# Edge attention on one core: the order and route of three groups of loads, and softmax keys laid out through DRAM

### What is the reference?

```python
def _edge_attention(xn, edge_index, ef, ew, Wq, bq, Wk, bk, Wv, bv, We, be, Wo, bo):
    q = (xn @ Wq + bq).reshape(n, H, DH)            # k and v likewise
    src, dst = (edge_index[0], edge_index[1])
    ep = ef @ We + be
    scores = jnp.einsum('ehd,ehd->eh', q[dst], k[src] + ep[:, None, :]) * scale
    scores = scores * ew[:, None]
    m = jax.ops.segment_max(scores, dst, num_segments=n)
    ex = jnp.exp(scores - m[dst])
    s = jax.ops.segment_sum(ex, dst, num_segments=n)
    attn = ex / s[dst]
    out = jax.ops.segment_sum(attn[:, :, None] * v[src], dst, num_segments=n)
    return out.reshape(n, D) @ Wo + bo

# _L0_gnn_ref
xn = _layernorm(x, ln1_g, ln1_b)
x = x + alpha * _edge_attention(xn, ...)
xn = _layernorm(x, ln2_g, ln2_b)
x = x + beta * (jax.nn.gelu(xn @ W1 + b1, approximate=False) @ W2 + b2)
...
# _L0_ffn_ref: each token through the top 2 of 8 experts, outputs summed
# the whole: x is 6250 x 256, 100,000 edges sorted by dst, 64 edge features, 8 heads of 32
x = x + _L0_gnn_ref(_layernorm(x, axis=-1), edge_attr_64, edge_weight, edge_index, ...)
x = x + _L0_ffn_ref(_layernorm(x, axis=-1)[None], ...)[0]
```

### What does the change do?

Three things are done. In the front stage the late two of x's four parts are issued by ScalarE instead of by SyncE behind the weights. In the same stage the keys are written to a new array in DRAM once VectorE has made them and read back by 16 copies, one for each chunk, each spread over 8 partitions, as soon as the first 27 windows of x have been normalised (the copies land where x was); the score stage drops its 13 batches of key copies, transposes and evictions and the small copy between partitions. In the gather stage the first eight loads of v are issued ahead of the dense stages' weights, and the loop of loads starts at the second lap.

```diff
--- before.py
+++ after.py
@@ -142,20 +142,15 @@
 
         @block.sync
         def _(sp):
-            def load_x(n):
+            for n in range(2):
                 part = slice(*PARTS[n])
                 sp.dma_start(xs[:, part, :], x_w[:, part, :]).then_inc(x_in[n], 16)
-
-            load_x(0)
-            load_x(1)
             with nc.allow_non_contiguous_dma(reason="two short vectors"):
                 sp.dma_start(g1[:], a.ln1_g.rearrange("o (c p) -> p (o c)", p=P)).then_inc(w_in, 16)
                 sp.dma_start(b1[:], a.ln1_b.rearrange("o (c p) -> p (o c)", p=P)).then_inc(w_in, 16)
             sp.dma_start(wqkv[:], a.wqkv.rearrange("(c p) n -> p c n", p=P)).then_inc(w_in, 16)
             sp.dma_start(bqkv[:], bcast(a.bqkv, [P, 3 * D])).then_inc(w_in, 16)
             sp.dma_start(be[:], bcast(a.be, [P, DH])).then_inc(w_in, 16)
-            load_x(2)
-            load_x(3)
             sp.dma_start(last_i[:], bcast(a.last_dst, [P, EDGE_TILES])).then_inc(loaded, 16)
             with sp.Fori(0, WINDOWS // 2) as i:
                 for u in range(2):
@@ -207,8 +202,19 @@
             pool.dma_start(g.first_key[:].bitcast(i32), bcast(a.groups_d[2:3, :], [P, GCOLS * P])).then_inc(rows_in, 16)
             pool.wait_ge(laid, 1)
             pool.dma_start(a.rel_d.rearrange("o (c p e) -> p (o c) e", p=P, e=P), relb_g[:]).then_inc(rows_out, 16)
-            pool.wait_ge(rows_out, 112)
-            pool.wait_ge(rows_in, 80)
+            pool.wait_ge(laid, 2)
+            pool.dma_start(a.key_d.rearrange("o (c p e) -> p (o c) e", p=P, e=P), key_g).then_inc(rows_out, 16)
+            pool.wait_ge(rows_out, 128)
+
+            pool.wait_ge(xn_ready, CHUNK // D + 1)
+            nc.gpsimd.memset(g.gap[0:HEADS, 0:1], -5.0).then_inc(consts, 1)
+            in_chunks = a.key_d[0:1, 0:CHUNKS * CHUNK].rearrange("o (c e) -> (o c) e", c=CHUNKS)
+            pool.dma_start(g.gap[0:HEADS, 1:], bcast(in_chunks[0:1, :], [HEADS, CHUNK])).then_inc(rows_in, 16)
+            for c in range(1, CHUNKS):
+                keys = a.key_d[0:1, c * CHUNK - 1:(c + 1) * CHUNK]
+                pool.dma_start(g.gap[c * HEADS:(c + 1) * HEADS, :], bcast(keys, [HEADS, CHUNK + 1])).then_inc(rows_in, 16)
+            pool.wait_ge(consts, 11)
+            pool.wait_ge(rows_in, 80 + 16 * CHUNKS)
 
         @block.vector
         def _(dve):
@@ -439,6 +445,9 @@
                         norm(w + 2, u)
 
             early, late = slice(0, FIRST), slice(FIRST, WINDOWS)
+            for n in range(2, len(PARTS)):
+                part = slice(*PARTS[n])
+                act.dma_start(xs[:, part, :], x_w[:, part, :]).then_inc(x_in[n], 16)
             act.sem_inc(xT_ready, 2)
             root(early, 1)
             root(early, 2)
@@ -568,11 +577,8 @@
         k_free, ef_free = t.sem("sc_k_free"), t.sem("sc_ef_free")
         ep_used, q_used, q_ready = t.sem("sc_ep_used"), t.sem("sc_q_used"), t.sem("sc_q_ready")
         spread, far_ready, hot_ready = t.sem("sc_spread"), t.sem("sc_far"), t.sem("sc_hot")
-        keys_in, consts, cleared = t.sem("sc_keys_in"), t.sem("sc_consts"), t.sem("sc_cleared")
-        keys_laid, keys_turned, keys_copied = t.sem("sc_keys_laid"), t.sem("sc_keys_turned"), t.sem("sc_keys_copied")
+        consts, cleared = t.sem("sc_consts"), t.sem("sc_cleared")
         gap_cut = t.sem("sc_gap_cut")
-        key_rows = t.sb("key_rows", [P, 2, 4 * P])
-        KEY_BATCHES = CHUNK_STEPS // 4
         KEYS_A_TRIP = CHUNK // TRIPS
         staged, w_in = t.sem("sc_staged"), t.sem("sc_w_in")
         block = ctx.enter_context(nc.Block())
@@ -592,7 +598,7 @@
                     sp.dma_start(ef[rows, p, s // 2, :],
                                  ef_t[bass.ds(tile, 1), :, :].rearrange("o d e -> (o d) e")).then_inc(ef_in[p], 16)
 
-            sp.wait_ge(cleared, 2)
+            sp.wait_ge(cleared, 1)
             for s in range(2):
                 sp.dma_start(we[s * ED:(s + 1) * ED, s * DH:(s + 1) * DH], a.We).then_inc(w_in, 16)
             def load_trips(first, end):
@@ -607,7 +613,6 @@
         def _(pool):
             nc.gpsimd.memset(we[:], 0.0).then_inc(cleared, 1)
             nc.gpsimd.memset(ones_b[:], 1.0).then_inc(consts, 1)
-            nc.gpsimd.memset(g.gap[0:HEADS, 0:1], -5.0).then_inc(cleared, 1)
             nc.gpsimd.memset(one_p[:], 1.0).then_inc(consts, 1)
             nc.gpsimd.iota(minus_p[:], [[0, 1]], base=0, channel_multiplier=-1,
                            allow_small_or_imprecise_dtypes=True).then_inc(consts, 1)
@@ -677,13 +682,6 @@
                 nc.vector.tensor_tensor(trip_scores, trip_scores, bcast(trip_ew, [P, BODY * UNIT, HEADS]),
                                         ALU.mult)
 
-            keys = g.rel[:, 0:STEPS].rearrange("p (c j) -> p j c", c=CHUNKS)
-            for b in range(KEY_BATCHES):
-                if b >= 2:
-                    dve.wait_ge(keys_turned, b - 1)
-                nc.vector.tensor_copy(key_rows[:, b % 2, :].rearrange("p (j c h) -> p j c h", j=4, h=HEADS),
-                                      bcast(keys[:, 4 * b:4 * b + 4, :][:, :, :, None], [P, 4, CHUNKS, HEADS])).then_inc(keys_laid, 1)
-            dve.wait_ge(keys_in, 16)
             add_edges(0, 0, 0)
             times_q(0, 0)
             with dve.Fori(0, TRIPS - 1) as i:
@@ -725,12 +723,6 @@
 
             for n in range(BODY):
                 nc.scalar.copy(stage[:, n, :], g.src[:, n * UNIT:(n + 1) * UNIT]).then_inc(staged, 1)
-            for b in range(KEY_BATCHES):
-                act.wait_ge(keys_turned, b + 1)
-                nc.scalar.copy(g.gap[:, 1 + b * 512:1 + (b + 1) * 512], spread_ps[b % 2][:]).then_inc(keys_copied, 1)
-            act.wait_ge(keys_copied, KEY_BATCHES)
-            act.wait_ge(cleared, 2)
-            act.dma_start(g.gap[HEADS:P, 0:1], g.gap[0:P - HEADS, CHUNK:CHUNK + 1]).then_inc(keys_in, 16)
             act.wait_ge(consts, 3)
             select(0, 0)
             with act.Fori(0, TRIPS - 1) as i:
@@ -779,15 +771,6 @@
             pe.sem_inc(ef_free, BODY)
             pe.sem_inc(far_ready, 2)
             pe.sem_inc(q_ready, 2)
-            for b in range(KEY_BATCHES):
-                pe.wait_ge(keys_laid, b + 1)
-                if b >= 2:
-                    pe.wait_ge(keys_copied, b - 1)
-                for j in range(4):
-                    last = nc.tensor.transpose(spread_ps[b % 2][:, j * P:(j + 1) * P],
-                                               key_rows[:, b % 2, j * P:(j + 1) * P], g.ident[:])
-                last.then_inc(keys_turned, 1)
-            pe.wait_ge(keys_copied, KEY_BATCHES)
             pe.wait_ge(w_in, 32)
             pe.wait_ge(consts, 3)
             spread_rows(0, 0, 0)
@@ -977,6 +960,15 @@
 
         @block.sync
         def _(sp):
+            def load_rows(j, r):
+
+                base = base_of(mybir.EngineType.SP, j)
+
+                sp.wait_ge(summed, j + 1)
+                sp.dma_start(v[:, r, :, 0:D], v_steps[:, bass.ds(base, UNIT), :]).then_inc(v_in[r], 16)
+
+            for j in range(RING):
+                load_rows(j, j)
             sp.dma_start(g.wo[:], a.Wo.rearrange("(c p) n -> p c n", p=P)).then_inc(dense_in, 16)
             sp.dma_start(g.bo[:, 0, :], bcast(a.bo, [P, D])).then_inc(dense_in, 16)
             sp.dma_start(g.alpha[:], bcast(a.alpha, [P, 1])).then_inc(dense_in, 16)
@@ -989,13 +981,9 @@
             sp.dma_start(b2[:], bcast(a.b2, [P, D])).then_inc(dense_in, 16)
             sp.dma_start(beta[:], bcast(a.beta, [P, 1])).then_inc(dense_in, 16)
             sp.dma_start(g.wg[:], a.Wg.rearrange("(c p) n -> p c n", p=P)).then_inc(dense_in, 16)
-            with sp.Fori(0, LAPS) as i:
+            with sp.Fori(1, LAPS) as i:
                 for r in range(RING):
-                    j = i * RING + r
-                    base = base_of(mybir.EngineType.SP, j)
-
-                    sp.wait_ge(summed, j + 1)
-                    sp.dma_start(v[:, r, :, 0:D], v_steps[:, bass.ds(base, UNIT), :]).then_inc(v_in[r], 16)
+                    load_rows(i * RING + r, r)
             sp.wait_ge(dense_in, 16 * 11)
 
         @block.scalar
@@ -1955,6 +1943,7 @@
     a.groups_d = nc.dram_tensor("groups_scratch", (3, GCOLS * P), i32, kind="Internal").ap()
     a.xn_d = nc.dram_tensor("xn_table", (OUT_WINDOWS * P, D), fp32, kind="Internal").ap()
     a.steps_d = nc.dram_tensor("steps_scratch", (2, STEPS_UP), i32, kind="Internal").ap()
+    a.key_d = nc.dram_tensor("key_scratch", (1, STEPS_UP * P), fp32, kind="Internal").ap()
     a.rel_d = nc.dram_tensor("rel_scratch", (1, STEPS_UP * P), bf16, kind="Internal").ap()
     program(nc, a)
     result = run_bass_kernel_spmd(nc, [{"in_" + name: array for name, array in arrays.items()}], core_ids=[0])
```

### What did one profiled run look like?

How to read it: one execution, slowest core, us unless ns; L and a number is a source line. 1 busy time by engine, 2 the same in 40 slices (tenths; PEclk the granted TensorE clock), 3 DMA queues, 4 the chain that set the end, 5 groups by cost and what they waited for, 6 DMA issues and landing times. The chain is left out here.

```text
span 2768.5 us, 46758 instructions
## 1 busy us (share of the span) xinstructions
PE 2330.5 (84%) x9899; PEld 1834.2 (66%) x9900; DVE 1757.7 (63%) x2885; ACT 1162.9 (42%) x2477; POOL 1440.5 (52%) x1650
## 2 busy tenths in 40 slices
PE   7887777777787777762699999989999966999998
PEld 4555555555555555541588888768888855888887
DVE  6547777777776777779699999873444447222222
ACT  3332332323332333322788888654454520333332
POOL 0327777777777777760565666440000001677776
PEclk9997877778778878775799999999999987999999
DMA  5449999999999999980899999634111110444444
GB/s 182 97 147 345 338 338 337 346 338 342 339 343 334 343 340 340 341 274 0 258 294 295 293 294 295 218 90 160 49 52 49 53 36 16 67 70 71 73 70 59
DMA packets 446189, 576.40 MB, mean 208 GB/s; under 512 B 44430, under 2 KB 379486, under 8 KB 446030
## 3 DMA queue, kind: packets, MB, share of 16 engines
q0 software_dynamic: 91424, 259.01, 31.0%
q1 hardware_dynamic: 244640, 207.97, 24.0%
q10 hardware_dynamic: 110094, 109.07, 11.2%
HBM read 425.17 MB, written 150.71 MB: 208 GB/s over the span
## 5 line engine op out<-in xcount | busy, mean ns | idle before, releaser
L623 POOL DMA_INDIRECT x_or_keys<-kv_table,k_stage x832 | 787.7, 947 | 258.2 <-issue 224.1
L774 PE MATMUL q_ps<-r,onehotT 128*128 x1664 | 580.7, 510 | 112.3 <-ACT onehotT L703 112.0
L774 PEld LDWEIGHTS q_ps<-r,onehotT 128*128 128x128 f32 x1664 | 404.9, 255 | 200.6 <-issue 130.2
L1097 PE MATMUL sum_ps<-x_or_keys 128*128 128x264 f32 x1984 | 443.3, 387 | 21.2 <-DVE x_or_keys L1048 21.2
L1097 PEld LDWEIGHTS sum_ps<-x_or_keys 128*128 128x128 f32 x1984 | 378.0, 191 | 86.5 <-DVE x_or_keys L1048 21.6
L642 DVE TENSOR_TENSOR x_or_keys<-x_or_keys,ep_ps 128x1024 f32<-128x1024 f32 x208 | 253.5, 1219 | 235.0 <-DMA x_or_keys<-kv_table,k_stage 228.2
L709 ACT COPY k_stage<-src 128x4 int32 x204 | 39.4, 193 | 704.6 <-DVE x_or_keys L642 699.4
L1048 DVE TENSOR_TENSOR x_or_keys<-x_or_keys 128x1024 f32<-128x1024 f32 x248 | 301.8, 1217 | 14.9 <-DMA x_or_keys<-v_by_step 14.9
L649 DVE TENSOR_TENSOR x_or_keys<-x_or_keys,q_ps 128x1024 f32<-128x1024 f32 x208 | 252.6, 1214 | 55.3 <-PE q_ps L774 55.1
L758 PE MATMUL ep_ps<-we,ef 128*128 128x64 f32 x832 | 158.4, 321 | 130.4 <-DVE x_or_keys L642 122.9
L1009 ACT ACTIVATE far_v<-iota_row,place_v 128x128 bf16<-128x128 f32 x744 | 243.2, 389 | 51.1 <-POOL place_v L1025 45.1
(11 more groups left out here) (282 smaller groups left out, 3134.8 us busy)
## 6 DMA issues: line engine op xcount, KB each, us to landing
x_or_keys<-v_by_step SPq DMA_DIRECT2D x248, 512.0 KB, 4.8
v_by_step<-x_or_keys ACTq DMA_DIRECT2D x208, 512.0 KB
ef<-in_ef_t SPq DMA_DIRECT2D x832, 32.0 KB
x_or_keys<-kv_table,k_stage POOLq DMA_INDIRECT x832
kv_table<-x_or_keys SPq DMA_DIRECT2D x50, 256.0 KB, 2.0
expert_w<-in_E POOLq DMA_DIRECT2D x2, 4096.0 KB, 22.1
xs_o<-in_x SPq DMA_DIRECT2D x25, 256.0 KB, 2.7
xs_f<-in_x SPq DMA_DIRECT2D x25, 256.0 KB, 2.8
```

The source lines that it names most:

```text
L623: nc.gpsimd.indirect_dma_start(out=k[:, p, s, :], out_offset=None, in_=a.kv_d, in_offset=bass.IndirectOffsetOnAxis(ap=stage[:, p, s:s + 1] ...
L774: last = nc.tensor.matmul(q_ps[p % 2][:, s * D:(s + 1) * D], onehotT[:, p % 2, s, :], g.q[:, bass.ds(win, 1), :].rearrange("p o d -> p (o ...
L1097: last = nc.tensor.matmul(sum_ps[r][:, 0:ACC], onehot[:, r, s, :], v[:, r, s, :], start=(s == 0), stop=(s == UNIT - 1))
```

### What were the times without the change?

| | |
|---|---|
| measured time, median of 3 (lowest to highest) | 2767.91 us (2767.82 to 2771.43) |
| profiled execution, its own time | 2770.28 us |
| its span | 2768.5 us |
| TensorE matmul busy | 2330.5 us (84%) |
| VectorE busy | 1757.7 us (63%) |
| GpSimd busy | 1440.5 us (52%) |
| ScalarE busy | 1162.9 us (42%) |
| DMA, mean over the span | 208 GB/s |
| first matmul of the front; first of the gather stage | 16.45 us; 1341.2 us |

### What did the forecast say?

The serial kernel's stages were taken as paced by TensorE in front and gather, GpSimd in scores. Sum: 2767.9 + 6 - 1.6 - 6.5 = 2765.8; forecast 2765.5 us, range 2757 to 2773.

### Faster or slower?

The kernel now needs 1.5% more time.

The changed kernel takes 2813.91 us (median of 4, 2802.96 to 2815.42) against 2767.93 us before: ratio 1.0154, 95% interval 1.0128 to 1.0181. It is slower by 46 us, past the upper end of the range that was given (2757 to 2773). The profiled execution has a span of 2811.3 us, 42.8 us more than before.

What follows compares the result with a forecast made beforehand.

Steps and rivals of the forecast that it cites:

- The key copies: Front stage: the 3.4 MB of key copies meet the kv stores and cost plus 1 us.
- sentence on the other side: Strongest contrary case: x and key copies delay the front 10 us, refill takes back most gather gain; about 2775 us.
- Late parts of x on a second queue: Front stage: shared DMA engines slow x's halves; TensorE starts 3 to 7 us later, taken as plus 5 us.
- The score stage: GpSimd paces the scores, so dropped transposes matter little; smaller late-start wait and faster first gathers give minus 1.6 us.
- V's first rows ahead of the weights: Gather stage: V first gives up to 12.75 us, partly lost at the ninth load; taken as minus 6.5 us.
- The ninth load: Gather stage: waits 12.75 us behind the weights, issued near 1341, needed near 1343; starts some 6 us late.

### Why was the prediction wrong?

The main cause of the 46 us is the 16 copies of the softmax keys from DRAM: with the key layout alone put back as it was, the kernel took 2769.7 us, 0.9998 of the time of before (95% interval 0.9988 to 1.0007), against 2813.9 with it.

**The key copies were priced at 1 us; they cost 44.** This is the step that failed. The prediction let the 3.4 MB meet the front stage's stores of k and v (the kv stores) and charged one microsecond, without a row that gave a rate for such copies. Issued alone, after the last kv store, they took 57 us from the first packet to the last one's end. That is 60 GB/s, where the score stage moves 339. Each copy writes 8 partitions that lie side by side, all from the same keys in DRAM, in unbroken runs of 26.6 KB. Beside the kv stores, in the changed kernel, they took 54.5 us. Three runs with the same bytes, also beside the stores, were faster:

- In copies to 8 partitions 16 apart the packets took 31 us (kernel 2794.0 us).
- In copies to 16 partitions 8 apart they took 17 us (kernel 2780.9 us).
- To the same neighbouring partitions, in runs of 2 KB, they took 34 us (kernel 2789.2 us).

So both the layout and the length of the runs count. The first two of these also made the partitions of a copy read different keys instead of the same, so they do not say how much of the gain is the destination's and how much the source's. A copy issued by another engine than GpSimd was not tried either.

The Trainium skill, page "SBUF — State Buffer", section "Door 1: The DMA port swizzle", says that four neighbouring partitions share a port and that a transfer gets 27.2 GB/s for each port that it reaches. By that rule the three layouts with long runs reach 2, 4 and 8 ports, and 3.41 MB would take, as an estimate, 63, 31 and 16 us. The traces agree in order and nearly in size, with 57, 31 and 17 us. For the short runs to neighbouring partitions the same estimate is 63 us and the trace has 34, so the rule, taken for each copy by itself, is not the whole account; the measurement decides.

**What a slow transfer does to the stage was missed.** The time is lost not because anyone needs the keys early, but because kv stores share the DMA engines with the copies. A store of 256 KB landed in 2.0 us before, and in 26.4 us beside the copies (median of five). There are two kv buffers, which cover two windows, about 5.6 us; the rest stopped VectorE for 47.7 us in four waits, and TensorE behind it. The Trainium skill, page "DMA: Bandwidth & Descriptors", section "Queues, rings and completion order", says that a DMA engine turns from one queue to the next only between packets. The trace agrees: each 26.6 KB run was one packet of some 2.8 us, and eight such packets started about every 3.3 us. A store is 128 packets of 2 KB; for most of the stretch about half of them went at once, and of the rest only 11 to 16 between two rounds of keys. With the runs cut to 2 KB the waits fell to 24.1 us.

**The weakest point was visible.** The prediction's own sentence on the other side put x and the key copies together at 10 us, which gave 2775 us, outside its own range of 2757 to 2773. It had the right place and no measure for it: no row of before shows a copy to a few neighbouring partitions, and the range should have been wide on that side.

**Late parts of x on a second queue: 5 us slower forecast, 4.05 measured.** The first two parts landed later: the statistics of the second started 5.3 us after those of the first instead of 3.5, and TensorE's first work moved from 16.45 to 20.50 us. The mechanism and the size were right.

**The score stage: 1.6 us gain forecast; 1.0 gained there, 2.1 lost behind it.** GpSimd does pace it: its 832 gathers took 1044.9 us of busy and idle time after (789.2 and 255.7) and 1045.9 before. VectorE's first addition came 8.3 us after the first gather instead of 15.5, and the gathers gained only 1.0 us from the first to the last. The stretch from the last gather to the gather stage's first DMA issue, which the prediction left at nothing, took 96.2 us (1271.2 to 1367.4) instead of 94.2 (1226.8 to 1320.9); the cause is open. That the removed transposes were worth next to nothing was right.

**V's first rows ahead of the weights: 6.5 us gain forecast, 1.8 measured.** The step was right in kind and too large. The sums started 6.6 us after the stage's first DMA issue instead of 20.3. The ninth load was forecast to wait for the weights' issues, 12.75 us, and to hold TensorE up by 6 us. These issues took 16.9 us this time; the load went out 24 us after the first, and TensorE waited 8.94 us for it. Its matmuls were also 2.9 us longer busy (446.2 against 443.3), which the prediction held fixed. Of 13.7 us gained at the start 11.9 were given back, more than was allowed for.

Without the key copies the other two parts nearly cancel: 4.15 us lost in the front, 2.3 gained in the gather stage and 1.0 behind it, in a kernel whose time can't be told from that of before.

### What carries over to other kernels?

Price a DMA by where it lands, not only by its bytes: here copies to a few neighbouring partitions ran at 60 GB/s where the score stage's traffic has 339. Cutting the same bytes so that each copy touches partitions far apart is a small edit, and it gave back 33 of 44 us, though the kernel was then still 10 us slower than before. Ask also who else uses the DMA engines at that time and how many buffers stand behind them; a slow transfer that nobody waits for can stop a stage whose small stores have two buffers. Moving work off engines that do not pace a stage brings little: here taking out 13 batches of transposes shortened the gathers' stretch by 1.0 us in 1044, because GpSimd set the time.

### What was not expected of the hardware?

- Copies of 208 KB to 8 neighbouring partitions take 3.6 us each even when nothing else moves, eight packets at a time, and leave about half of the DMA engines' time unused (share 0.48 from 186 to 246 us). With 8 partitions 16 apart up to 16 packets were under way, and the keys' share was 0.79.
- With runs of 2 KB the same neighbouring partitions were filled in 34 us instead of 57.
- Beside such copies a 256 KB store from SyncE's queue took thirteen times as long as usual, 26.4 against 2.0 us.
- The changed kernel's times spread more (2802.96 to 2815.42) than those of before (2767.82 to 2771.43); why was not tried.
